# Graph attention over a layer norm: rows centred and clipped first, their deviation multiplied in at the store of h

**Profile.** One profiled execution on the slowest core, in us unless ns is written; L12 is line 12 of the kernel. 1 busy time (PEld: TensorE's weight loads), 2 busy tenths in 40 slices (PEclk: granted clock), 3 DMA queues, 4 the chain that ended last, 5 costly groups with the idle time before them and its releaser, 6 DMA issues.

```text
span 1150.5 us, 26138 instructions
## 1 busy us (share of the span) xinstructions
PE 1056.5 (92%) x9277; PEld 927.4 (81%) x9277; DVE 806.7 (70%) x1348; ACT 228.1 (20%) x528; POOL 680.4 (59%) x673
## 2 busy tenths in 40 slices
PE   6995528899999999999999999999999999799996
PEld 5774427688888888888888888888888888588885
DVE  4777986577777777666667666767676664799763
ACT  3775471232222200000000000000000110000101
POOL 4552226477766667776666666666666663434741
PEclk8997669999999999999999999999999999899998
DMA  9500448688888798888888888888888885233860
GB/s 212 103 1 0 148 148 310 231 307 315 310 318 316 274 359 333 309 317 326 311 310 311 314 314 316 317 325 318 312 327 318 308 310 219 99 136 140 316 263 21
DMA packets 52714, 294.57 MB, mean 256 GB/s; under 512 B 6992, under 2 KB 15824, under 8 KB 19920
## 3 DMA queue, kind: packets, MB, share of 16 engines
q0 software_dynamic: 43008, 285.24, 66.9%
q1 hardware_dynamic: 8832, 8.39, 3.5%
q10 hardware_dynamic: 848, 0.66, 0.2%
HBM read 285.87 MB, written 8.39 MB: 256 GB/s over the span
## 4 chain that ended last, share of the span: by engine, by line
PE 73%; DVE 14%; issue 7%; DMA 2%; DVEq 1%; ACT 1%; POOL 0%; ACTq 0%; SPq 0%; POOLq 0%
PE acc L1151 69%; PE acc L1078 3%; DVE work L839 2%; DMA adj_ring<-in_adj,adj_idx_now 2%; DVE late L606 2%; DVE work L842 2%; DVE work L869 2%; DVE tables L626 1%; DVE work L834 1%; PE acc L1070 1%; DVE tables L751 1%; ACT adj_ring L478 1%; DVE late L612 0%; DVE work L741 0%; DVE tables L798 0%
## 5 line engine op out<-in xcount | busy, mean ns | idle before, releaser
L1151 PE MATMUL acc<-tables,work 128*128 128x257 f16 x8576 | 952.8, 274 | 42.5 <-DVE work L869 38.2
L1151 PEld LDWEIGHTS acc<-tables,work 128*128 128x128 fp8e4 x8576 | 842.9, 98 | 152.3 <-issue 44.2
L395 POOL DMA_INDIRECT adj_ring<-in_adj,adj_idx_now x248 | 346.5, 1397 | 224.5 <-issue 75.0
L842 DVE TENSOR_SCALAR work<-adj_ring 128x2048 fp8e4<-128x2048 int32 x244 | 332.1, 1383 | 66.5 <-issue 51.4
L869 DVE STREAM_TRANSPOSE work<-work 128x512 uint32<-128x512 uint32 x268 | 188.5, 706 | 137.7 <-PE acc L1151 137.7
L406 POOL DMA_INDIRECT out<-late,out_idx_now x64 | 159.9, 2498 | 124.4 <-DVE late L911 123.9
L550 ACT ACTIVATE late<-late,rden 128x256 f32<-128x256 f32 x64 | 32.5, 508 | 492.2 <-DVE late L899 492.2
L542 ACT ACTIVATE late<-acc 128x257 f32<-128x257 f32 x64 | 24.7, 385 | 352.2 <-PE acc L1151 352.0
L400 POOL DMA_INDIRECT late<-in_x,x_idx_now x64 | 63.0, 985 | 19.5 <-issue 18.9
L907 DVE SCALAR_TENSOR_TENSOR late<-late 128x256 f32<-128x256 f32 x64 | 27.2, 425 | 65.6 <-ACT late L551 65.6
L1078 PE MATMUL acc<-adj_ring 128*128 128x258 f32 x256 | 70.0, 398 | 0.0
(11 more groups left out here) (152 smaller groups left out, 414.1 us busy)
## 6 DMA issues: line engine op xcount, KB each, us to landing
tables<-in_x SPq DMA_DIRECT2D x28, 256.0 KB, 11.1
adj_ring<-in_adj,adj_idx_now POOLq DMA_INDIRECT x248, 7.4
late<-in_x,x_idx_now POOLq DMA_INDIRECT x64, 8.5
out<-late,out_idx_now POOLq DMA_INDIRECT x64, 6.0
tables<-in_x SPq DMA_DIRECT2D x8, 64.0 KB, 3.9
tables<-in_x SPq DMA_DIRECT2D x4, 128.0 KB, 4.2
adj_ring<-in_w ACTq DMA_DIRECT2D x1, 256.0 KB, 3.3
adj_ring<-in_a ACTq DMA_DIRECT2D x2, 128.0 KB, 3.8
```

What stands on the lines that cost most here:

```text
L395: nc.gpsimd.indirect_dma_start(adj_ring[:, g, :], None, adj_rows, bass.IndirectOffsetOnAxis(ap=rows, axis=0))\
L842: nc.vector.tensor_scalar(dst, src, 0, None, ALU.is_gt, saturate=False).then_inc(s_last, 1)
L1151: last = nc.tensor.matmul(acc[b][where][a][:, 0:FD], turned[:, slot_, m % PB, :, m // PB], tables[:, c, m, a, 0:FD], start=(m == 0), stop= ...
```

**Timings so far.**

| what | value |
|---|---|
| median of three runs | 1154.27 us (1152.79 to 1156.06) |
| the profiled execution's own time | 1152.22 us |
| its span | 1150.5 us |
| TensorE busy, of the span | 1056.5 us (92%) |
| VectorE busy, of the span | 806.7 us (70%) |
| line of the chain with the largest share: the matmuls of the second stage, L1151 | 69% |
| last store of h ends (chain: 96.69 + 0.44) | 97.13 us |

**Task.**

```python
h = jnp.maximum(_layernorm(x, axis=-1), 0.0)      # x: 8192 x 256; (x - m) / sqrt(v + eps)
h = h @ W1 + b1                                    # 256 x 256
e = leaky_relu((h @ a1)[:, None] + (h @ a2)[None, :] + b2, 0.2)
attention = softmax(where(adj > 0, e, -1e12), axis=1)     # adj: 8192 x 8192 int32
out = x + elu(attention @ h)
```

**Change tried.** The shift by the mean and the clipping stay in ScalarE's activation, now without a scale; the reciprocal deviation becomes the per-partition scalar of the VectorE instruction that stores h, which was an addition and becomes a multiplication with an addition. The signed mean `neg` follows `bn_aggr` on VectorE, and the square root comes after the first activation of its own group. The first group of 8 is split into two of 4. `HOSTS` says among the stores of which chunks a group's statistics are taken. TensorE turns two chunks ahead of the projection where it was one, and makes 12 warming matmuls where it made 14. ScalarE issues the loads of b1 and b2 after its first square root. The diff without the hunks that only drop a semaphore and a helper:

```diff
@@ -76,10 +76,13 @@
     TILES = N // P
     PAIRS = TILES // 2
     GX = 8
-    PARTS = [(0, 2), (2, 2), (4, 4)] + [(m, GX) for m in range(GX, CH, GX)]
+    PARTS = [(0, 2), (2, 2), (4, 4), (8, 4), (12, 4)] + [(m, GX) for m in range(2 * GX, CH, GX)]
     GROUPS = len(PARTS)
+    HOSTS = {3: (0, 2), 4: (2, 5), 5: (5, 10), 6: (10, 17), 7: (17, 25), 8: (25, 33), 9: (33, 41),
+             10: (41, 49)}
     RING = 4
-    WARM = 14
+    LEAD = 2
+    WARM = 12
     TB = 4
     HG = 2 * TB
     STEPS = CH // TB
@@ -163,10 +166,10 @@
             return part.rearrange(f"p ({' '.join(axes)}) -> p {' '.join(axes)}", **dict(zip(axes[:-1], dims[:-1])))
 
         stats = before(2, GX, 6)
-        mv = before(2, GX, 2)
-        sd = before(2, GX)
-        rstd = before(2, GX)
-        shift = before(2, GX)
+        mv = before(CH, 2)
+        neg = before(CH)
+        sd = before(CH)
+        rstd = before(CH)
         hsum = before(F)
         grid = before(2, CH)
         grid2 = before(2, CH)
...
@@ -448,16 +446,15 @@
             act.dma_start(w1_sb[:, :, 0:F], w1.rearrange("(a k) f -> k a f", a=KK)).then_inc(s_weights, 16)
             act.dma_start(a_bc[:, 0, :], a1.rearrange("(o f) -> o f", o=1).broadcast_to((P, F))).then_inc(s_weights, 16)
             act.dma_start(a_bc[:, 1, :], a2.rearrange("(o f) -> o f", o=1).broadcast_to((P, F))).then_inc(s_weights, 16)
+            act.wait_ge(s_dve, 1)
+
+            nc.scalar.activation(flag[:, :], eps_col[:, :], ACT.Sqrt)
             act.dma_start(b_bc[:, 0:F], b1.rearrange("(o f) -> o f", o=1).broadcast_to((P, F))).then_inc(s_const, 16)
             act.dma_start(b2_bc[:, :], b2.rearrange("(o f) -> o f", o=1).broadcast_to((P, 1))).then_inc(s_const, 16)
 
-            act.wait_ge(s_dve, 1)
-
-            nc.scalar.activation(flag[:, :], eps_col[:, :], ACT.Sqrt)
-
             def deviation(u):
-                n = PARTS[u][1]
-                nc.scalar.activation(sd[:, u % 2, 0:n], mv[:, u % 2, 0:n, 1], ACT.Sqrt, bias=eps_col[:, :]).then_inc(s_sd, 1)
+                m, n = PARTS[u]
+                nc.scalar.activation(sd[:, m:m + n], mv[:, m:m + n, 1], ACT.Sqrt, bias=eps_col[:, :]).then_inc(s_sd, 1)
 
             def copy_turned(c):
 
@@ -470,21 +467,17 @@
             def group(u):
 
                 m, n = PARTS[u]
-                act.wait_ge(s_rs, u + 1)
+                act.wait_ge(s_var, u + 1)
                 act.wait_ge(s_x[u], 64)
                 for c in range(m, m + n):
                     if c >= RING:
                         act.wait_ge(s_tp, c + 1 - RING)
-                    nc.scalar.activation(hn[:, c % RING, :], xs[:, c, :], ACT.Relu, scale=rstd[:, u % 2, c - m:c - m + 1],
-                                         bias=shift[:, u % 2, c - m:c - m + 1]).then_inc(s_norm, 1)
+                    nc.scalar.activation(hn[:, c % RING, :], xs[:, c, :], ACT.Relu, bias=neg[:, c:c + 1]).then_inc(s_norm, 1)
+                    if c == m:
+                        deviation(u)
                     if c:
                         copy_turned(c - 1)
-                    if c == m + half(n) and u + 1 < GROUPS:
-                        act.wait_ge(s_var, u + 2)
-                        deviation(u + 1)
-
-            act.wait_ge(s_var, 1)
-            deviation(0)
+
             for u in range(GROUPS):
                 group(u)
             copy_turned(CH - 1)
@@ -605,44 +598,38 @@
                     dve.wait_ge(s_x[u], 64)
                 put(nc.vector.bn_stats(stats[:, u % 2, k, :], xs[:, PARTS[u][0] + k, :]))
 
-            def statistics(u):
-                n = PARTS[u][1]
+            def means(u):
+                m, n = PARTS[u]
                 dve.wait_ge(s_dve, chain[0])
                 for k in range(n):
-                    last = nc.vector.bn_aggr(mv[:, u % 2, k, :], stats[:, u % 2, k, :])
-                    if k < n - 1:
-                        put(last)
-                last.then_inc(s_var, 1)
-
-            def scale_and_shift(u):
-                n = PARTS[u][1]
+                    aggregate = nc.vector.bn_aggr(mv[:, m + k, :], stats[:, u % 2, k, :])
+                    link(aggregate) if k == n - 1 else put(aggregate)
+                nc.vector.tensor_scalar(neg[:, m:m + n], mv[:, m:m + n, 0], -1.0, None, ALU.mult).then_inc(s_var, 1)
+
+            def statistics(u):
+                for k in range(PARTS[u][1]):
+                    statistic(u, k)
+                means(u)
+
+            def inverse(u):
+                m, n = PARTS[u]
                 dve.wait_ge(s_sd, u + 1)
-                link(nc.vector.reciprocal(rstd[:, u % 2, 0:n], sd[:, u % 2, 0:n]))
-                nc.vector.scalar_tensor_tensor(out=shift[:, u % 2, 0:n], in0=mv[:, u % 2, 0:n, 0], scalar=-1.0,
-                                               in1=rstd[:, u % 2, 0:n], op0=ALU.mult, op1=ALU.mult).then_inc(s_rs, 1)
+                link(nc.vector.reciprocal(rstd[:, m:m + n], sd[:, m:m + n]))
 
             def store_h(m):
                 dve.wait_ge(s_hp, m + 1)
-                nc.vector.tensor_tensor(h32[:, m, 0:FE], bank[RING + m % RING][:, 0:FE], b_bc, ALU.add).then_inc(s_h, 1)
-
-            def group(u):
-                m, n = PARTS[u]
-                more = PARTS[u + 1][1] if u + 1 < GROUPS else 0
-                for k in range(n // 2):
-                    for i in range(k * more // (n // 2), (k + 1) * more // (n // 2)):
-                        statistic(u + 1, i)
-                    store_h(m + k)
-                if more:
-                    statistics(u + 1)
-                for k in range(n // 2, half(n)):
-                    store_h(m + k)
-                if more:
-                    scale_and_shift(u + 1)
-                for k in range(half(n), n):
-                    store_h(m + k)
-
-            for k in range(PARTS[0][1]):
-                statistic(0, k)
+                nc.vector.scalar_tensor_tensor(out=h32[:, m, 0:FE], in0=bank[RING + m % RING][:, 0:FE],
+                                               scalar=rstd[:, m:m + 1], in1=b_bc, op0=ALU.mult, op1=ALU.add).then_inc(s_h, 1)
+
+            def hosted(m):
+                for u, (first, end) in HOSTS.items():
+                    if first <= m < end:
+                        n, some = PARTS[u][1], end - first
+                        for k in range((m - first) * n // some, (m - first + 1) * n // some):
+                            statistic(u, k)
+                        if m == end - 1:
+                            means(u)
+
             statistics(0)
 
             def attend(i, c, row, weight):
@@ -651,19 +638,24 @@
 
             dve.wait_ge(s_weights, 48)
             put(attend(0, 0, w1_sb[:, 0, 0:F], w1_sb[:, 0, F:F + 1]))
-            scale_and_shift(0)
             put(attend(1, 0, w1_sb[:, 1, 0:F], w1_sb[:, 1, F:F + 1]))
             put(attend(2, 1, w1_sb[:, 0, 0:F], w1_sb[:, 0, F + 1:F + 2]))
             attend(3, 1, w1_sb[:, 1, 0:F], w1_sb[:, 1, F + 1:F + 2]).then_inc(s_w, 1)
+            statistics(1)
             dve.wait_ge(s_const, 32)
             link(attend(4, 0, b_bc[:, 0:F], b_bc[:, F:F + 1]))
             put(attend(5, 1, b_bc[:, 0:F], b_bc[:, F + 1:F + 2]))
             link(nc.vector.tensor_tensor(b_bc[:, F:F + 1], b_bc[:, F:F + 1], b2_bc[:, :], ALU.add))
+            statistics(2)
             for u in range(GROUPS):
+                m, n = PARTS[u]
                 if u == GROUPS - 1:
                     dve.wait_ge(s_h, CH - GX)
                     put(nc.vector.tensor_copy(st[:, :, 0:CH - GX], h32[:, 0:CH - GX, F:FE].rearrange("p m c -> p c m")))
-                group(u)
+                inverse(u)
+                for k in range(n):
+                    hosted(m + k)
+                    store_h(m + k)
 
 
             dve.wait_ge(s_h, CH)
@@ -1081,16 +1073,18 @@
 
             for _ in range(WARM):
                 nc.tensor.matmul(bank[2 * RING - 1][:, 0:P], ident, ident, start=True, stop=True)
-            turn_chunk(0, 0)
+            for k in range(LEAD):
+                turn_chunk(0, k)
             pe.wait_ge(s_w, 1)
-            for k in range(1, GX):
+            for k in range(LEAD, GX):
                 turn_chunk(0, k)
-                project(0, k - 1)
+                project(0, k - LEAD)
             with pe.Fori(1, CH // GX) as u:
                 for k in range(GX):
                     turn_chunk(u * GX, k)
-                    project(u * GX - GX, GX - 1) if k == 0 else project(u * GX, k - 1)
-            project(CH - GX, GX - 1)
+                    project(u * GX, k - LEAD) if k >= LEAD else project(u * GX - GX, k + GX - LEAD)
+            for k in range(GX - LEAD, GX):
+                project(CH - GX, k)
 
             pe.wait_ge(s_eye, 3 + 6 * QUADS + 4)
             pe.wait_ge(s_ends, 1)
```

More of the change, by code:

```diff
@@ L229, in adjacency_attention @@
         s_sd = sem("s_sd")
-        s_rs = sem("s_rs")
         s_tp = sem("s_tp")
@@ L306, in mixed @@
             return (lists[0] < T + 1) & (T < lists[1])
-        def half(n):
```

(1 more changed line is left out.)

**Effect.** Faster: a run takes 1.0% less time than it did.

The changed kernel takes 1142.31 us (median of four runs, 1139.45 to 1144.92) against 1155.16 us before (1152.79 to 1157.93, the three runs of the table and a fourth): 12.9 us less. The ratio on record is 0.9895, with a 95% interval of 0.9868 to 0.9923; it is not the quotient of the two medians, which is 0.9889. The profiled execution took 1141.64 us, its span is 1139.9 us. The last store of h ends at 82.76 + 0.50 = 83.26 us, where it ended at 97.13 us: the first stage is 13.9 us shorter.

The account below looks back on a forecast made before the run. The prediction took TensorE's 1.09 us a chunk plus hand-overs to bound the first stage. Savings of 6.8 us at boundaries and 5 us at the start made about 12 us, giving 1142 us, range 1137 to 1148.

Parts of the forecast that it names:

- The boundaries between groups of 8: First stage: 9.86 us a group against TensorE's 8.72 leaves 1.14 us wait at each of six boundaries; 6.8 us should go.
- a hand-over at each group's end: First stage: the chain alternates between TensorE and a wait for statistics, square root, reciprocal and shift, 1.14 us a group.
- The start: First chunks: with statistics ahead, chunk 4 at about 14 us, chunk 8 at about 22 instead of 26.85; 5 us more saved.
- if the clock did not fall: TensorE at the start: without a fall of its clock about 1138 us; if low till 35 us, about 1147 us.
- the lower clock costs something at the start: TensorE after the early idle gaps: granted clock 0.66 in 20 to 25 us, part of the way still lower after the change.
- What the stage saves the whole program saves: Whole kernel: only loads of x overlap later work with the first stage, so its about 12 us come off the total.
- VectorE held: First stage: VectorE must hold, with about 0.95 us a chunk including small instructions, below TensorE's 1.09 us.
- strongest case for a slower kernel: Store from PSUM takes twice 427 ns, VectorE about 1.4 us a chunk, kernel about 1160 us; slower had chance 0.03.

**Why the prediction was right in the time, and which steps missed.**

The main cause of the 12.9 us is that the statistics of a group no longer come too late for the queues that use them. The first stage, up to the last store of h, ends at 83.26 us instead of 97.13 us, 13.9 us earlier: 6.8 us are six waits at the boundaries between groups of 8, and 7.0 us are the start. With the deviation put back into the activation and the rest of the change left, the early statistics above all, the kernel took 1141.72 us and the stage ended at 84.56 us. With TensorE turning one chunk ahead instead of two the changed kernel took 1142.53 us, so the lead is not the cause. The other half, the deviation multiplied in at the store with the groups and the statistics where they were, took 1149.58 us and ended the stage at 89.70 us. Whether the split of the first group of 8 gives a part of its own was not tried.

**The boundaries between groups of 8: 6.8 us were forecast, and they went.** The prediction took a group's 9.86 us less eight times 1.09 us as the wait, 1.14 us at each of six boundaries. After the change a chunk takes 1.09 us throughout and no hand-over is on the chain.

**What that wait was, the prediction named wrongly.** It said that the chain alternates between TensorE and a hand-over at each group's end, made of "statistics, square root, reciprocal and shift". At these boundaries the reciprocal and the shift were not on the chain, and the hold came in the middle of a group. The chain of waits of the kernel before, ahead of the activations at 34.61 us and 44.47 us, reads

```profile
33.39 0.43 DVE tables L626
33.82 0.56 DVE late L612 x8
34.38 0.03 issue
34.40 0.02 ACT late L460
...
38.88 0.43 DVE tables L626
39.30 0.66 DVE late L606 x2
...
43.67 0.56 DVE late L612 x8
```

so it was `bn_aggr` (L612) that released the square root (L460), and the square root, placed after the sixth of eight activations, held the seventh, which needed nothing from it. The page "PSUM — Partial Sum Buffer" of the Trainium skill, section "Engine vs sequencer instructions", says that ScalarE's and VectorE's queues are strict FIFO; this trace agrees, with 1.50 us of ScalarE idle before that square root. The prediction also missed VectorE: from 38.88 to 44.23 us, 5.35 of the 9.86 us of a group, the chain stands on its stores and on the statistics (L606) among them. Moving the square root two chunks later in the kernel before, and reciprocal and shift one store later, brought the period from 9.86 to 9.50 us; then the reciprocal, behind a store in VectorE's queue, was what the next activation waited for. Either half of the change removes these six waits: the early statistics, because they are ready whenever they are asked for, and the deviation at the store, because the activation then asks only for the mean, and only at its own group.

**The start: 5 us were forecast, 7.0 came** (13.9 less 6.8). The prediction had chunk 4 normalized at about 14 us and chunk 8 at about 22 us; they are at 13.31 and 18.11 us, chunk 8 instead of 26.85 us. Those 8.7 us are more than the 7.0 us because ScalarE now runs further ahead of TensorE: on TensorE, the projection of chunk 8 starts at 22.00 instead of 29.04 us. The term was too small because the prediction reckoned with 2 us a chunk from chunk 4 to chunk 8; the granted clock was 0.50 only from 12.5 to 15.75 us and 1.00 from 16 us, and chunks took 1.09 us from there. For the same reason the prediction asked too much for the clock: it gave 1138 us if the clock did not fall, 4 us less than with it, but 3.25 us at half the clock cost about 1.6 us (an estimate, half of the stretch), and with one chunk of lead and the clock at 1.00 from 10 to 25 us the kernel took 1142.53 us. The forecast that the lower clock costs something at the start was sound: the kernel before, with TensorE kept busy in its waits, ended the stage 2.2 us earlier in one profile. The rest of the start is waits for the statistics of the small groups, and the runs show them mostly gone only with the early statistics: with the deviation at the store alone, chunk 8 is still normalized at 25.93 us.

**"What the stage saves the whole program saves" is borne out only roughly.** The prediction's sum was 6.8 + 5 = 12 us; the stage gave 13.9 us and the medians 12.9 us, and the interval of the ratio, taken of 1155.16 us, is 8.9 to 15.2 us, which holds all three. So it is partly luck that 1142 us came out within 0.4 us although the start was sized 2 us too small. In the two profiled executions only 1150.5 - 1139.9 = 10.6 us are left. 1.7 of the 3.3 us between can be named: the eight matmuls that spread the thresholds over the partitions took 3.70 us before, 5.40 us after, and 3.70 us again in the changed kernel with one chunk of lead, here in this order:

```profile
141.03 3.70 PE acc L1138 x8
```

```profile
127.17 5.40 PE acc L1132 x8
```

```profile
125.98 3.70 PE acc L1132 x8
```

Over the 5.40 us the granted clock was 0.57 (128 to 132 us), over the 3.70 us of the kernel before it was 1.00. What follows the stage took between 1053.4 and 1060.0 us in the seven profiles (span less last store), and 1057.7 us in the one with one chunk of lead, in spite of its 3.70 us. So 3 us between two single profiles mean little, and whether anything is really given back stays open.

**VectorE held, as forecast.** About 0.95 us a chunk were forecast against TensorE's 1.09; 8.53 us busy in 10 us are 0.93 us a chunk, and at its fullest, from 20 to 25 us, 4.83 us in 5 are 1.05. The forecast had the store at the 427 ns of the addition, as if the multiplication cost nothing; it took 481 ns. The prediction's strongest case for a slower kernel, about 1160 us, was a store of twice its 427 ns, which didn't come.

**What to carry to other kernels.**

When an engine's queue is in order, an instruction that prepares the next group holds everything behind it while it waits for its own input; here ScalarE sat idle for 1.50 us so. Look in the chain of waits for a small instruction, such as a square root of 128x8 elements, between two long engines, and ask for its input earlier, or put it where the input is already there, before rewriting the arithmetic. Of a change with several parts, try each part alone: here the arithmetic that names the change was not needed for the time (1141.72 us without it, 1142.31 us with it), and moving the statistics was (1149.58 us without that).

**What the hardware showed beyond that.**

TensorE's granted clock was less settled than its waits. After a wait of 2.4 us the changed kernel ran from 12.5 to 15.75 us at the lower level (0.50); with TensorE turning one chunk ahead instead of two, where a projection falls into that wait and the longest is 1.3 us, the clock was 1.00 from 10 to 25 us. But the kernel before had 0.53 from 13 to 16 us, and the same kernel with only its later square roots moved, whose code is the same up to there, had 1.00, after a wait of 2.05 us where the kernel before had waited 2.54 us. A gain of one or two microseconds that rests on the clock at such a start is not one to count on.

One more operation with a per-partition scalar cost VectorE 54 ns in the store from PSUM (427 to 481 ns at 128x258); without its per-partition scale ScalarE's activation took 90 ns less (590 to 500 ns at 128x256).
